# Gated delta-rule layer on 8 cores: group 3's block inversion split between GpSimd and VectorE, 31 dummy products, new instruction orders

## The chip, the cores and the metric

The kernel runs on the 8 NeuronCores of one Trainium2 chip; each core takes one half of a sequence and writes its own rows of the result. Each core has five engines that run their own instruction streams and meet at semaphores: TensorE (PE, with weight loads shown as PEld), VectorE (DVE), ScalarE (ACT), GpSimd (POOL) and SyncE (SP), which here issues all DMAs. The metric is the device time in microseconds of the slowest of the 8 cores. Before the change it is 235.57 us, the median of 3 runs (233.91 to 235.58).

## The reference

```python
xn = _layernorm(x)                                  # x: 4 sequences, 512 tokens, 256 features
qkv = _causal_dwconv_silu(xn @ qkv_w.T, conv_w)     # 16 q heads, 4 k and 4 v heads of 128; 4 taps
q = _l2norm(q) * DK ** (-0.5); k = _l2norm(k)       # k and v are shared by 4 heads
alpha = exp(log_sigmoid(xn @ gk_w.T) / 16); beta = sigmoid(xn @ b_w.T)
def step(S, (q_t, k_t, v_t, a_t, b_t)):             # over the 512 tokens, per head
    S = S * a_t
    delta = (v_t - k_t @ S) * b_t
    S = S + outer(k_t, delta)
    return S, q_t @ S
o = rmsnorm(o) * out_norm_w * silu(xn @ g_w.T)
s = o @ o_w.T
g = silu(w3q @ (sigmoid(w1q @ xn) * (w2q @ xn)))    # w1q..w3q: ternary, thresholds from mean |w|
return x + s * g
```

The listing is shortened; the steps and their order are the reference's.

## The kernel before

**Tiling.** A core works on 512 tokens in 4 chunks of 128 (`NC`), of which the last two are its own (`NQ`), and on the 16 heads in 4 groups of 4 (`HG`), numbered 0 to 3. A step is named by its stage, an index and the group: P4.2 is the projection of the fifth tile (first the k tile, then v, then four q) of group 2, Rd1.0 the state update of chunk 1 of group 0.

**Start.** PE runs `WARM` dummy products (line 803), then transposes the normalised x (XT, line 791; one half is copied by ACT, line 984, the other by DVE, line 1202). P multiplies by the weights (line 552), ACT starts the convolution (line 823), DVE adds taps (Ca, Cb, Cc, line 1004), POOL adds the last tap (Cd, line 465), ACT applies silu (H, line 841). Beside it runs the feed-forward part: ACT sums |w1|, |w2|, |w3| (Fsum, line 979), PE adds up over partitions (line 762), DVE makes thresholds and ternary weights (Fth, Ft, lines 1183 to 1193). The decays start with Zlog (log-sigmoids on DVE, line 1142).

**One group.** The gram matrix of k times the decays gives, per chunk and head, a 128 x 128 triangular matrix; DVE writes it as BP (BB, lines 1049 and 1050). SP stores the 32 x 32 diagonal blocks and loads them back so that all 64 lie over partitions (BO line 402, BI line 418), with unit matrices (EY, line 410). IV inverts them by substitution: step s of 31 is one product and one subtraction (lines 357 and 360). SP stores the inverses (SI, line 423) and loads them to their places in U (PI, line 436); DVE turns them (Lt, lines 1061 to 1064); and Lc, Ld, Le, Lf on PE (lines 644 to 680), with copies on ACT and DVE, join blocks up to 128. Then come the chunks: Ra (line 688; on DVE line 1082), Rb (line 700), Rq (709), Rc (718; on DVE Rs, line 1108), Rd (728; on DVE line 1095). SQ and QK prepare q, FN (line 487 on POOL) and FS (DVE, line 1123) normalise and gate, OT and OUT project (lines 615 and 624) into one bank that adds up over all groups.

**Order.** Nothing is scheduled at run time: `ORDER` lists for each engine, and for SP, the stages in the order in which they are issued, and `HOME` gives each use of PSUM one of 8 banks. An engine that waits holds up all that stands behind it in its row. W is a filler of two dummy products (line 799).

**The inversion's division.** POOL's step is 4 of DVE's, as the two lists say:

```python
DVE_STEPS = [(s, s + 1) for s in range(STEPS)]
POOL_STEPS = [(s, min(s + 4, STEPS)) for s in range(0, STEPS, 4)]
```

so IV0 to IV3 on POOL are steps 0 to 15. In the kernel before, groups 1 and 2 are divided so (steps 16 to 30 on DVE), and groups 0 and 3 are inverted by DVE alone. Each step waits for the one ahead of it by a count, whichever engine did that:

```python
wait(eng, sub, n, 2 * s)
eng.tensor_tensor(t, col, row, ALU.mult).then_inc(sub.sem(n), 1)
wait(eng, sub, n, 2 * s + 1)
u = blkU[p][:, 0:r, s + 1:32]
eng.tensor_tensor(u, u, t, ALU.subtract).then_inc(sub.sem(n), 1)
```

Of the kernel before, what the change touches and what calls it, by code (L numbers as in the profile page):

```python
# [68 lines left out]
def wait(eng, count, n, k):  # L69

    if n >= 0 and count.after(n, k) > 0:
# [6 lines left out]
        XT0.0 XT1.0 P0.0 Fsum0.0 P1.0 W2.0 TK.0 W7.0 P2.0 P3.0 Zlin.0 W0.0 Fsum1.0 P4.0 P5.0 G0.0 TV.0 Zsum.0  # L78
        Fsum2.0 P0.1 Zrow.0 G1.0 P1.1 P2.1 W5.0 GR.0 E0.0 E1.0 E2.0 E3.0 Fu0.0 TK.1 Fu1.0 GR.1 E0.1 E1.1 Fu2.0
        E2.1 E3.1 Fu3.0 W6.0 Fu4.0 P3.1 SQ0.0 P4.1 TV.1 P5.1 P0.2 Fu5.0 QK0.0 QK1.0 Fd0.0 SQ1.0 P1.2 Fd1.0 P2.2  # L80
        P3.2 QK0.1 TK.2 Lc0.0 E0.2 GR.2 Ld0.0 SQ0.1 E1.2 Le0.0 E2.2 E3.2 Lf0.0 P4.2 Rb0.0 SQ1.1 W4.0 Rd0.0 P5.2
        Ra1.0 P0.3 Rb1.0 QK1.1 Rd1.0 G0.1 Ra2.0 Rq2.0 Rb2.0 P1.3 P2.3 E0.3 TK.3 E1.3 Lc0.1 E2.3 Rc2.0 Rd2.0
        Ld0.1 TV.2 E3.3 GR.3 Le0.1 Rq3.0 P3.3 P4.3 Ra3.0 G1.1 Lf0.1 W3.0 P5.3 Rb0.1 TV.3 Rb3.0 Rd0.1 Rc3.0 QK0.2
        Ra1.1 G0.2 Rb1.1 QK1.2 Rd1.1 SQ0.2 Lc0.2 Ra2.1 Rq2.1 Ld0.2 Rb2.1 OT0.0 Le0.2 W1.0 G1.2 Lf0.2 QK0.3 Rb0.2
        Rd2.1 QK1.3 OT1.0 OUT0.0 OUT1.0 Rc2.1 Rd0.2 Ra3.1 Ra1.2 Rq3.1 Rb3.1 Rb1.2 Rc3.1 Rd1.2 G0.3 Ra2.2 Lc0.3
        Rq2.2 SQ1.2 Ld0.3 Rb2.2 Le0.3 Rd2.2 Lf0.3 OT0.1 OT1.1 Rb0.3 Ra3.2 Rd0.3 Rc2.2 Ra1.3 OUT0.1 Rb1.3 Rb3.2
        Rd1.3 Rq3.2 Rc3.2 Ra2.3 OUT1.1 Rb2.3 Rq2.3 Rd2.3 Rc2.3 SQ0.3 Ra3.3 OT0.2 Rq3.3 Rb3.3 OT1.2 SQ1.3 Rc3.3
# [1193 lines left out]
```

## Time and profile before

| what | us |
|---|---|
| median of 3 runs (lowest, highest) | 235.57 (233.91, 235.58) |
| the profiled execution's own time | 234.21 |
| its span on the slowest core (5), first to last instruction | 232.2 |
| busy: PE / DVE / ACT / POOL | 195.9 / 184.0 / 130.1 / 77.2 |

The rows below come from the profiled execution, most of them from core 5. Times are microseconds from the start of its span. A row of a timeline is one run of like instructions: its start, its length, engine, line, operation, result and operands, their shapes and the count; in brackets how long the engine had stood idle and what ended that. PE's times overlap a little, since matmuls are pipelined. PEclk is the clock that TensorE was granted, as a share of the full one.

### The profile page before, as it was taken

The page shows a single profiled execution, that of the slowest core. Times are in us where ns is not written, and L with a number is a line of the kernel's source. Part 1 is how long each engine was busy: PE and PEld are TensorE (multiplying, and loading weights), DVE is VectorE, ACT ScalarE, POOL GpSimd, SP SyncE. Part 2 cuts the span into 40 slices and gives each one's busy share as a digit, 9 for nine tenths or more (in the row PEclk, how much of TensorE's full clock was granted, in tenths as well). Part 3 has the DMA queues.
Part 4 walks back from the last instruction along what each step waited for, and adds up shares of the span by engine and source line. Part 5 has one row for each costly group of instructions (what it writes and reads, how often), then busy time and mean ns, then how long its engine had stood idle before and what let it go on. Part 6 is the DMA issues. An engine that isn't in the chain of part 4 may idle for free.

```text
span 232.2 us, 4381 instructions; the slowest of 8 cores (226.9 to 232.2 us)
## 1 busy us (share of the span) xinstructions
PE 195.9 (84%) x1431; PEld 139.1 (60%) x1431; DVE 184.0 (79%) x531; ACT 130.1 (56%) x303; POOL 77.2 (33%) x145
## 2 busy tenths in 40 slices
PE   7786979769756797699698979989969989999973
...
DVE  5728699999889899999699899999995972557632
...
PEclk9977999999997999999999999999997999999999
...
DMA packets 32641, 18.16 MB, mean 78 GB/s; under 512 B 26924, under 2 KB 28780, under 8 KB 32620
## 3 DMA queue, kind: packets, MB, share of 16 engines
...
q8 instruction: 11, 0.18, 0.3%
...
## 4 chain that ended last, share of the span: by engine, by line
DVE 38%; PE 26%; DMA 10%; POOL 7%; issue 7%; ACT 6%; SPq 3%; DVEq 0%; ACTq 0%; POOLq 0%
DVE blkt L357 9%; DVE blkU L360 5%; PE bank L624 4%; PE bank L700 4%; PE bank L552 4%; DMA blkB<-diag 4%; DVE cacc L1004 3%; DVE xall L360 3%; DMA diag<-BP 3%; POOL blkt L357 2%; PE bank L709 2%; POOL xall L360 2%; PE bank L718 2%; DMA xall<-in_x 2%; PE bank L728 2%
## 5 line engine op out<-in xcount | busy, mean ns | idle before, releaser
L1004 DVE SCALAR_TENSOR_TENSOR cacc<-bank,cwt,cacc 128x256 f32<-128x256 f32 (+3 forms) x56 | 32.7, 593 | 9.3 <-ACT cacc L823 8.4
L552 PE MATMUL bank<-xnT,wt 128*128 128x259 f32 (+1 forms) x96 | 34.0, 491 | 3.8 <-DVE raws L1197 1.4
L552 PEld LDWEIGHTS bank<-xnT,wt 128*128 128x128 f32 x96 | 17.9, 197 | 12.8 <-issue 7.6
L465 POOL TENSOR_TENSOR cacc<-cacc,last_tap 128x256 f32<-128x256 f32 x16 | 11.6, 725 | 31.3 <-DVE cacc L1004 31.3
L841 ACT ACTIVATE QT<-cacc 128x256 f32<-128x256 f32 x16 | 6.6, 412 | 19.4 <-POOL cacc L465 18.7
L823 ACT ACTIVATE cacc<-bank,cwt 128x256 f32<-128x256 f32 (+1 forms) x24 | 13.1, 547 | 4.7 <-PE bank L552 4.4
L1108 DVE SCALAR_TENSOR_TENSOR outs<-outs,eG,bank 128x128 f32<-128x128 f32 x32 | 8.9, 341 | 8.6 <-PE bank L718 8.5
L563 PE MATMUL bank<-wg,xnT 128*128 128x512 f32 x32 | 15.1, 595 | 0.2 <-ACT U L889 0.2
L624 PE MATMUL bank<-wot,outs 128*128 128x256 f32 x64 | 14.6, 379 | 0.0
L357 DVE TENSOR_TENSOR blkt<-blkU,blkB 128x126 f32<-128x126 f32 (+22 forms) x46 | 12.7, 276 | 2.1 <-DMA blkB<-diag 0.7
L487 POOL TENSOR_TENSOR fo<-fx,nhalf 128x8 f32<-128x8 f32 x4 | 6.6, 1639 | 21.7 <-DVE fx L1115 21.7
L360 DVE TENSOR_TENSOR xall<-xall,blkt 128x126 f32<-128x126 f32 (+22 forms) x46 | 12.1, 264 | 1.6
L624 PEld LDWEIGHTS bank<-wot,outs 128*128 128x128 f32 x64 | 11.9, 190 | 2.4 <-issue 0.7
L507 POOL COPY T<-T 32x512 f32<-32x512 f32 x4 | 2.4, 599 | 32.4 <-DVE T L1061 32.4
L360 DVE TENSOR_TENSOR blkU<-blkU,blkt 128x126 f32<-128x126 f32 (+22 forms) x46 | 11.8, 257 | 1.6
L357 DVE TENSOR_TENSOR blkt<-xall,c 128x126 f32<-128x126 f32 (+22 forms) x46 | 11.8, 256 | 1.2
L357 POOL TENSOR_TENSOR blkt<-xall,c 128x126 f32<-128x126 f32 (+14 forms) x16 | 5.6, 352 | 17.9 <-DMA c<-diag 16.9
L1123 DVE SCALAR_TENSOR_TENSOR outs<-outs,fo,SG 128x128 f32<-128x128 f32 x32 | 9.0, 346 | 1.9 <-POOL fo L487 1.8
L907 ACT ACTIVATE w<-bank,rk 128x512 f32<-128x512 f32 x8 | 5.5, 688 | 7.9 <-PE bank L700 7.9
L930 ACT ACTIVATE sq<-outs 128x128 f32<-128x128 f32 x32 | 9.4, 303 | 0.4 <-DVE outs L1108 0.3
L945 ACT ACTIVATE outs<-bank,wv 128x512 f32<-128x512 f32 x8 | 5.5, 690 | 7.4 <-PE bank L615 7.3
L803 PE MATMUL bank<-zb 128*128 128x512 bf16 x26 | 8.5, 508 | 1.3 <-POOL zb L526 1.3
...
## 6 DMA issues: line engine op xcount, KB each, us to landing
...
```

The lines of the kernel that those rows point to most:

```text
L357: eng.tensor_tensor(t, col, row, ALU.mult).then_inc(sub.sem(n), 1)
L360: eng.tensor_tensor(u, u, t, ALU.subtract).then_inc(sub.sem(n), 1)
L465: pool.tensor_tensor(a, a, last_tap[t % 2][:, :], ALU.add).then_inc(C["tapped"].sem(n), 1)
L552: mm = pe.matmul(bank("P", t, n)[:, 0:SEQ - lo], wt[:, t, kk, :], xnT[:, kk, lo:SEQ], start=(kk == 0), stop=(kk == KD - 1))
L563: mm = pe.matmul(bank("G", i, n)[:, :], xnT[:, kk, c * P:(c + 1) * P], wg[:, kk, :], start=(kk == 0), stop=(kk == KD - 1))
L624: mm = pe.matmul(total[:, i * D:(i + 1) * D], OT[i % 2][:, h * P:(h + 1) * P], wot[:, h, :], start=(n == 0 and i == 0 and h == 0), stop=(n ...
L700: mm = pe.matmul(b[:, h * P:(h + 1) * P], heads(U[p], c)[:, h, :], rhs, start=True, stop=True)
L823: act.activation(cacc[t % 2][:, 0:w - lo], b[:, lo:w], ACT.Identity, scale=cwt[:, n, t, 3:4]).then_inc(C["raw"].sem(n), 1)
L930: last = act.activation(sq[:, h * P:(h + 1) * P], OB[:, i * CW + h * P:i * CW + (h + 1) * P], ACT.Square, accum_out=so[p][:, HG * i + h:HG ...
L1004: dve.scalar_tensor_tensor(a, b, cwt[:, n, t, 3 - d:4 - d], a, ALU.mult, ALU.add).then_inc(C["conv"].sem(n), 1)
L1108: last = dve.scalar_tensor_tensor(o, o, eG[:, j:j + 1], bank("Rc", c, n)[:, h * P:(h + 1) * P], ALU.mult, ALU.add)
L1123: last = dve.scalar_tensor_tensor(o, o, fo[:, HG * i + h:HG * i + h + 1], SG[n][:, i * CW + h * P:i * CW + (h + 1) * P], ALU.mult, ALU.mult)
```

## The change

Group 3 is divided as groups 1 and 2 are: POOL gets IV0.3 to IV3.3 (steps 0 to 15), DVE keeps IV16.3 to IV30.3. `WARM` goes from 26 to 31. All five rows of `ORDER` and the banks in `HOME` are written anew; but for group 3's steps each row has the same stages as before, at other places. The computation is the same.

```diff
-WARM = 26
+WARM = 31
 FILL = 2
...
-        SK.3 Rk1.1 Cd3.3 Cd4.3 Rk0.2 Rk1.2 Rk2.1 Tc.2 Cd5.3 FN.0 Tc.3 Rk0.3 FN.1 Rk2.2 Rk1.3 Rk2.3 FN.2 FN.3""",
...
+        Cd2.3 Cd3.3 Rk0.2 Rk1.1 Rk2.1 Rk1.2 Cd4.3 FN.0 Tc.2 IV0.3 IV1.3 IV2.3 IV3.3 Cd5.3 FN.1 Rk0.3 Rk2.2 Tc.3
+        Rk1.3 Rk2.3 FN.2 FN.3""",
```

Three places of the new orders, as instructions. The first is ACT at the start of the program: L984 copies half of x's transpose, L823 starts a convolution, L979 are the sums of |w1|, |w2| (`raws`) and |w3| (`w`).

```order
 L811 UNCONDITIONAL_BRANCH
-L984 ACT_TABLE_LOAD
+L979 ACT_TABLE_LOAD
+L979 ACTIVATE BP,sums<-raws 128x1408
 L984 COPY xnT<-bank 128x512
-L823 ACTIVATE cacc<-bank,cwt 128x512
-L979 ACTIVATE BP,sums<-raws 128x1408 x2
+L979 ACTIVATE BP,sums<-raws 128x1408
+L823 ACTIVATE cacc<-bank,cwt 128x512
+L979 ACTIVATE BP,sums<-w 128x1280
+L823 ACTIVATE cacc<-bank,cwt 128x512
 L841 ACT_TABLE_LOAD
```

The sum of |w1| has moved ahead of the copy, that of |w2| ahead of the first convolution. PE at the same place: L803 are the dummy products, L791 the transposes, L762 the totals of the sums, L552 the projections (two products each), L799 a filler.

```order
-L803 MATMUL bank<-zb 128x512 x26
-L791 MATMUL bank<-cs,xall 128x128 x8
-L552 MATMUL bank<-xnT,wt 128x512 x2
+L803 MATMUL bank<-zb 128x512 x31
+L791 MATMUL bank<-cs,xall 128x128 x4
+L799 MATMUL bank<-zb 128x512 x2
+L791 MATMUL bank<-cs,xall 128x128 x4
 L762 MATMUL bank<-sums,cs 128x1
+L552 MATMUL bank<-xnT,wt 128x512 x4
+L799 MATMUL bank<-zb 128x512 x2
+L552 MATMUL bank<-xnT,wt 128x259 x2
```

The total of |w1| stood between the two projections of 512 columns and now stands ahead of both. The last place is DVE around step 16 of group 3, of before and then of the changed kernel: L357 and L360 are steps 15, 16 and 17 by their shapes (128x128, 128x135, 128x126), L1123 the gating FS1.0, L1095 the state update Rd2.1, L1023 the sums of SQ0.2; `sub1` is the count of group 3's steps.

```order
L357 TENSOR_TENSOR blkt<-xall,c 128x128 [waits sub1]
L360 TENSOR_TENSOR xall<-xall,blkt 128x8x16 [waits sub1]
L1123 SCALAR_TENSOR_TENSOR outs<-outs,fo,SG 128x128 [waits gate,nf]
L1123 SCALAR_TENSOR_TENSOR outs<-outs,fo,SG 128x128 x3
L357 TENSOR_TENSOR blkt<-xall,c 128x135 [waits sub1]
L360 TENSOR_TENSOR xall<-xall,blkt 128x9x15 [waits sub1]
```

```order
L1023 TENSOR_REDUCE qn<-bank 128x4 [waits sq]
L1123 SCALAR_TENSOR_TENSOR outs<-outs,fo,SG 128x128 [waits gate,nf]
L1123 SCALAR_TENSOR_TENSOR outs<-outs,fo,SG 128x128 x3
L1095 SCALAR_TENSOR_TENSOR w<-w,eGC,bank 128x128 [waits s1,oq1,su1]
L1095 SCALAR_TENSOR_TENSOR w<-w,eGC,bank 128x128 x3
L357 TENSOR_TENSOR blkt<-xall,c 128x135 [waits sub1,sub0]
L360 TENSOR_TENSOR xall<-xall,blkt 128x9x15 [waits sub1]
```

The steps 0 to 15 are gone from DVE's row, SQ0.2 and Rd2.1 stand ahead of step 16, and step 16 waits for a count that POOL now raises.

## Rows read from the trace of the kernel before

**Rows 1.** The span in 40 slices, core 5: busy tenths, and the granted clock
```profile
PE   7786979769756797699698979989969989999973
...
DVE  5728699999889899999699899999995972557632
...
PEclk9977999999997999999999999999997999999999
```

**Rows 2.** Timeline of PE, core 5: start, us, engine, line, operation, count, idle before
```profile
1.30 8.54 PE L803 MATMUL bank<-zb 128*128 128x512 bf16 x26 [1.30 <-POOL zb L526]
...
13.79 3.63 PE L552 MATMUL bank<-xnT,wt 128*128 128x512 f32 x4 [0.87 <-DVE xnT L1202]
...
19.86 3.07 PE L552 MATMUL bank<-xnT,wt 128*128 128x512 f32 x4
...
173.73 1.64 PE L709 MATMUL bank<-w,QT 128*128 128x128 f32 x8 [1.85 <-DVE outs L1108]
...
182.82 1.15 PE L644 MATMUL bank<-T,BP 128*64 128x64 f32 x32
```

**Rows 3.** One microsecond, core 5: each engine's busy time, PEclk, DMA share, GB/s
```profile
14.00:15.00 1.00, 1.00 (x2) 0.48 (x3) 0.00 (x0) 0.00 (x0) 0.92 (x2) 0.50 1.02 320
```

**Rows 4.** Timeline of PE, core 2: its first projection
```profile
12.87 1.96 PE L552 MATMUL bank<-xnT,wt 128*128 128x512 f32 x4 [0.88 <-DVE xnT L1202]
```

**Rows 5.** Timeline of ACT: the first and the last row of two sums
```profile
18.10 1.37 ACT L979 ACTIVATE BP<-raws 128x1408 f32<-128x1408 f32 x1
...
20.94 0.19 ACT L979 ACTIVATION_READ_ACCUMULATOR BP<-raws 128x1 f32 x1
```

**Rows 6.** DMA issues by line: count, KB, us to landing
```profile
raws<-in_w1t SPq DMA_DIRECT2D x1, 704.0 KB, 7.6
```

**Rows 7.** Timeline of SP: DMA issues at 4 us and around 140 us
```profile
4.45 0.43 SPq L444 DMA_DIRECT2D raws<-in_w1t  x1
...
136.45 0.38 SPq L423 DMA_DIRECT2D tri_d<-blkU  x1
140.10 1.91 SPq L436 DMA_DIRECT2D U<-tri_d  x4
...
146.06 1.07 SPq L418 DMA_DIRECT2D c<-diag  x2
```

**Rows 8.** Spans by core: the fastest
```profile
core 2: 226.9 us, clock 0.967
```

**Rows 9.** Timeline of DVE, core 5: start of the kernel, groups 2 and 3
```profile
23.69 2.32 DVE L1004 SCALAR_TENSOR_TENSOR cacc<-bank,cwt,cacc 128x511 f32<-128x511 f32 x3 [0.30 <-ACT cacc L823]
...
29.27 0.28 DVE L1142 COPY softplus<-bank 128x128 f32<-128x128 f32 x1
...
114.82 1.53 DVE L1004 SCALAR_TENSOR_TENSOR cacc<-bank,cwt,cacc 128x511 f32<-128x511 f32 x2 [2.10 <-ACT cacc L823]
...
126.41 1.17 DVE L357 TENSOR_TENSOR blkt<-blkU,blkB 128x135 f32<-128x135 f32 x1
...
150.80 0.18 DVE L357 TENSOR_TENSOR blkt<-xall,c 128x31 f32<-128x31 f32 x1
...
163.00 0.29 DVE L357 TENSOR_TENSOR blkt<-xall,c 128x135 f32<-128x135 f32 x1
...
172.37 0.18 DVE L360 TENSOR_TENSOR xall<-xall,blkt 128x16 f32<-128x16 f32 x1
```

**Rows 10.** Timeline of POOL, core 5: first and last steps of groups 1 and 2
```profile
71.97 0.24 POOL L357 TENSOR_TENSOR blkt<-xall,c 128x31 f32<-128x31 f32 x1 [16.91 <-DMA c<-diag]
...
91.88 0.46 POOL L360 TENSOR_TENSOR xall<-xall,blkt 128x128 f32<-128x128 f32 x1
...
110.15 0.24 POOL L357 TENSOR_TENSOR blkt<-blkU,blkB 128x31 f32<-128x31 f32 x1 [4.68 <-DMA blkB<-diag]
...
125.73 0.46 POOL L360 TENSOR_TENSOR blkU<-blkU,blkt 128x128 f32<-128x128 f32 x1
...
126.70 0.71 POOL L465 TENSOR_TENSOR cacc<-cacc,last_tap 128x256 f32<-128x256 f32 x1
```

More of the change, by code:

```diff
@@ L77 @@
     pe="""
[L78 to L87, printed above, removed]
@@ new lines @@
+        XT0.0 W2.0 XT1.0 Fsum0.0 P0.0 P1.0 W4.0 P2.0 Fsum1.0 P3.0 Zlin.0 TK.0 P4.0 G0.0 P5.0 P0.1 W6.0 Zsum.0
+        G1.0 Zrow.0 Fsum2.0 P1.1 P2.1 TK.1 GR.0 E0.0 E1.0 E2.0 E3.0 Fu0.0 Fu1.0 GR.1 E0.1 W7.0 E1.1 E2.1 TV.0
+        E3.1 P3.1 Fu2.0 W0.0 Fu3.0 P4.1 TV.1 Fu4.0 QK0.0 Fu5.0 P5.1 P0.2 SQ0.0 Fd0.0 P1.2 QK1.0 SQ1.0 P2.2 Fd1.0
+        E0.2 QK0.1 TK.2 E1.2 Lc0.0 SQ0.1 SQ1.1 Ld0.0 GR.2 E2.2 Le0.0 E3.2 P3.2 Lf0.0 Rb0.0 P4.2 TV.2 Rd0.0 P5.2
+        Ra1.0 P0.3 Rb1.0 QK1.1 Rd1.0 P1.3 Ra2.0 P2.3 Rq2.0 Rb2.0 G0.1 E0.3 Rc2.0 Lc0.1 E1.3 Rd2.0 E2.3 E3.3
@@ new lines @@
+        Ld0.1 TK.3 P3.3 Le0.1 Ra3.0 GR.3 P4.3 P5.3 Rb3.0 Lf0.1 Rq3.0 G1.1 Rb0.1 W3.0 Rd0.1 Rc3.0 QK0.2 Ra1.1
+        G0.2 SQ0.2 Rb1.1 G1.2 Lc0.2 Rd1.1 OT0.0 Ld0.2 Ra2.1 TV.3 Rq2.1 W5.0 Rb2.1 Le0.2 Rd2.1 OUT0.0 Lf0.2 Ra3.1
+        QK1.2 SQ1.2 Rb0.2 OT1.0 Rq3.1 Rd0.2 QK0.3 Ra1.2 Rc2.1 OUT1.0 Rb3.1 Rb1.2 QK1.3 Rc3.1 Rd1.2 G0.3 Ra2.2
+        Lc0.3 Rq2.2 Rb2.2 Ld0.3 Rd2.2 Le0.3 Rc2.2 Lf0.3 OT0.1 OT1.1 Rb0.3 Ra3.2 Rd0.3 Rq3.2 Ra1.3 OUT0.1 Rb1.3
+        Rb3.2 Rd1.3 Rc3.2 SQ0.3 Ra2.3 OUT1.1 Rb2.3 Rq2.3 Rd2.3 SQ1.3 Rc2.3 Ra3.3 OT0.2 Rq3.3 Rb3.3 OT1.2 W1.0
```

66 lines of the change are left out of this document (33 added, 33 removed).

## Prediction

> **What bounds the kernel now.** I read the per-core spans first, then the slices of the page, then the timelines of PE and DVE, and last the two other engines and SP at the places that the order moves. In the slices [rows 1] DVE is at eight or nine tenths from the sixth slice (29 us) to the thirtieth (174 us), with one dip to six near 112 us; after 180 us it falls to five and less while PE stands at nine. So there are three stages: a start up to about 29 us in which no engine is full, a long stretch limited by VectorE, and a tail of some 45 us limited by TensorE's own work. The tail begins at Lc0.3, the first product that reads the inverted blocks of head group 3: it starts at 182.82 [rows 2], and from there PE hardly pauses until the last output product.
>
> The start shows where time lies idle. PE's P0.0, the first projection, starts at 13.79 and takes 3.63 us [rows 2], at a granted clock of 0.5 [rows 3], which is the lower of its levels (1.2 of 2.4 GHz); on core 2 the same four products ran at full clock in 1.96 [rows 4]. P1.0 then starts only at 19.86, because the total of |w1| (Fsum0.0) stands ahead of it and ScalarE begins those absolute sums at 18.10 [rows 5], behind its copy for P0.0, although w1 was issued at 4.45 and landed 7.6 us later, at 12.05 [rows 6, 7]. Core 2, which had the faster P0.0, ended first of all, after 226.9 us [rows 8]. That is one case, but it says that a lead of some microseconds at the start is not lost later.
>
> **The change, part by part.** Times below for the changed kernel are on the scale of this trace.
>
> *A, the start.* ScalarE now takes the sum of |w1| first: 12.05 plus 1.37 and a short readout gives 13.6 (both sums with their readouts took from 18.10 to 21.1 before, 1.5 each). Its copy of transposed x comes behind it, and VectorE's copy behind the two thresholds that wait for PE's total: about 14.3, plus 0.7, so P0.0 starts at 15.2 instead of 13.79, a loss of 1.4. The five more dummy products, at the 0.33 us of the 26 there (8.54 us [rows 2]), fill up to 1.6 us of the gap that PE has between 9.84 and the transposes, and two filler products stand between the transposes. If that holds the clock, P0.0 ends at 15.2 + 1.96 = 17.2 (before: 17.42), and P1.0 follows at once instead of at 19.86. VectorE's first convolution then begins at 17.8 (0.6 us of ScalarE between), about as before, but the second, which began at 23.69, begins right behind it at 20.1; two more short ones follow, and the log-sigmoids (29.27 [rows 9]) come at 24.7: 4.6 us earlier. On the way to the first B blocks some of it goes, since ScalarE's table loads stay; I count 4.2. If P0.0 still runs at half clock it ends 1.7 us later, and all behind it, so 2.4 are left. Seven of the eight cores had the slow P0.0, and the slowest core sets the time. Ends: 0 (the wait for w1 eats it) and 4.2; I take 3.3, between the two cases that rows show.
>
> *B, VectorE's long stretch.* Its set of instructions between the start and group 2's second half is the same, so a lead passes through. Two dents change: the wait of 2.10 us at 114.82 [rows 9] was for ScalarE behind an add on GpSimd (Cd4.2) that stood behind the first steps of group 2's inversion and now stands ahead of them. And the division at 126.41 took 1.17 instead of 0.29, while GpSimd ran an add from 126.70 to 127.41 [rows 9, 10]. Against that, the transposes Lt.1 now can be reached before their data has come back. I take 1.0 gained at the start of IV16.2 (125.4 instead of 126.41); ends 0 and 2.4.
>
> *C, group 3's inversion.* VectorE loses the steps 0 to 15, 32 instructions between 150.80 and 163.00 [rows 9], some 9 of these 12.2 us, as three other stages of about 1 us stand between them. GpSimd does them instead, and the time of this chain, not VectorE's load, is what the tail waits for. From IV16.2 to the last step of group 2, T: 10.0 us before (126.41 to 136.4, when SP stores them [rows 7]), less 0.9 for the long division, plus 3.4 for Ra3.0, GR.3 and two B blocks that now stand inside: T = 125.4 + 12.5 = 137.9. The other two B blocks follow, and SP then issues: store of group 2 (SI.2), BO.3, PI.2, BI.3. PI.2 waits for the store, 3.65 us (136.45 to 140.10), issues for 1.91, and the blocks of group 3 land 4 to 5 us after BI.3's issue [rows 7]: T + 11.0 = 148.9, against 150.80 for the first step before. GpSimd's first half of group 2 took 110.15 to 126.19 [rows 10], 16.0, with two adds of 0.7 and one scaling of 1.0 in it: 13.7 alone. VectorE's second half is 163.00 to 172.55 [rows 9] with one state update in it: 8.5. With 1.0 for collisions and 0.2 for the handover: 148.9 + 13.7 + 1.0 + 0.2 + 8.5 = 172.3, against 172.55: 0.25 gained, in which B's 1.0 is already spent. From there to Lc0.3 nothing is shorter (store, load, two transposes), so the halving itself gains next to nothing: the chain is as long, it only runs on another engine.
>
> The collisions are not in the trace at this place: VectorE's gating products FS0.0 and FS1.0, eight instructions with two operands in SBUF, now run beside GpSimd. At least: none, as group 2's half ran beside a busy VectorE with no stretch to be seen. At most: eight waits for one instruction of the other, 0.46 [rows 10], 3.7. I take 1.0, near the lower end, because the rows of group 2 are the nearest.
>
> The 1.17 us of VectorE's division at 126.41, against 0.29 for the same kind [rows 9], ended when GpSimd's add did [rows 10]. The Trainium skill, SBUF — State Buffer, section "SBUF: two separate sides", has it that the two engines share one pair of ports, which an instruction with two SBUF inputs holds for its whole length while the other blocks. By that rule nearly every one of the eight products would hold up a step of GpSimd, and C would lose about 2 us where I put 1.0.
>
> *The wait that takes the place.* VectorE's step 16 of group 3 now waits for GpSimd's step 15. Queued behind it are Ra3.1, Ra1.2, QK1.2, Rs2.1, Rs3.1, Rd1.2 and Lt.3; PE waits for Ra3.1 at Rb3.1. PE has thirteen groups of products, of about 1 us each, between Rd2.1 and Rb3.1 in its row, so the 8.5 us are covered there. What then is late is Lc0.3 itself: PE has Ra2.2 done 2 to 3 us before the blocks are back.
>
> *D, the clock ahead of the tail.* Before, PE stood still for 1.85 us until 173.73 [rows 2], and in the slice behind it the page's clock falls to 7 tenths [rows 1]; 0.3 of that slice's 5.8 us, 1.7, is the most that it can have cost. The dent was hidden, as Lc0.3 waited for the blocks anyway. The new pause lies directly ahead of Lc0.3, and what a low clock costs there is paid. Ends: 0 and 1.7; I take 0.9, the middle, as the old pause had about the new one's length.
>
> *Sum.* −3.3 − 0.25 + 0.9 = −2.65. The profiled execution ran 234.21 with a span of 232.2: 231.6. The three runs lie at 233.91, 235.57 and 235.58, so the profiled one is 1.36 under the median and 0.3 above the lowest; I add 0.5 and forecast **232.1 us**, 1.5% below the median. Its own range, from the ends above: 228.5 to 236.
>
> **The rivals.**
> *The tail was waiting for VectorE, not for the blocks.* Then the 9 us that leave VectorE count: the pause of 1.85 and the 1.7 of slow clock behind it go as well, and the start gives its 4.2: 7.75 in all, so 226.5 + 0.5 = 227.0. For it: VectorE's slices stand at nine up to 174 us. Against it: step 30 of group 3 still ends about where it did, by C.
> *The start doesn't do what it says.* P0.0 stays at half clock, the wait for w1 costs what P1.0's gains, and new waits in the orders take the rest: 234.21 + 0.5 = 234.7, no change. For it: seven cores out of eight had the slow P0.0. Against it: P1.0 no longer waits for ScalarE in any case.
> *GpSimd's half is the slow one.* Its place is IV0.3 to IV3.3. Group 1's half took from 71.97 to 92.34, 20.4 us [rows 10], with the things that stood in between. If group 3's takes that, instead of 14.7, each microsecond goes straight through VectorE's wait to Lc0.3: +5.7, so 237.8, slower. It decides from 17.4 us on (no gain) and costs over 1% from 19.7 on. Against it: in the new row nothing stands between the sixteen steps, while adds that waited for VectorE stood in group 1's.
>
> **How the numbers follow.** Forecast 0.45, first rival 0.18, second 0.20, third 0.17. A measurement of this kernel can tell about 1%, 2.4 us, from no change. Of the forecast's 0.45, 0.31 lies below 233.2 and 0.14 within 1%. Faster: 0.31 + 0.18 = 0.49; within 1%: 0.14 + 0.20 = 0.34; slower: 0.17. The range of 227.5 to 237.5 holds the forecast, the second rival and parts of the others; below it lies about half of the first, above it some of the third.
>
> **What would show it right or wrong.** The start is right if P1.0 follows P0.0 directly, and Zlog0.0 starts near 25 us; it is wrong if P0.0 starts after 16 us or the log-sigmoids after 28. C is right if GpSimd's steps 0 to 15 of group 3 take 14 to 16 us without a break, VectorE stands idle ahead of step 16 and Lc0.3 starts where step 30 plus some 10 us puts it. The whole is wrong if VectorE's lead at the first B blocks is gone by Lt.1, or if PE reaches Lc0.3 after the blocks are there: then the first rival holds. A low clock in the slices right behind Lc0.3 would show D.

## The result and the profile after

The changed kernel takes 237.61 us, the median of 7 runs (236.50 to 239.31), against 234.97 for the kernel before beside it (7 runs, 233.91 to 235.58). The ratio is 1.014, with a 95% interval of 1.0106 to 1.0173: slower, where the forecast was 232.1. Ratios, here and below, leave out a slower state that some executions of any kernel here fall into; that leaves three of the five runs of `before_with_lead` and three of the six of `both_leads`. The changed kernel's profiled execution took 237.46 with a span of 235.7 us on core 7, the slowest; so most rows below are core 7's.

The page of the changed kernel, the span in 40 slices of 5.9 us ([rows 1] has the same lines of before):

```profile
PE   7939899498489997789959899999969999999973
...
DVE  4706898999799899999869999676685974377532
...
PEclk9985979979956999999988999999997999999999
```

VectorE's dip to six near 112 us has become one in the next slice, at 118 to 124 us, and between 147 and 171 us, where the sixteen steps were taken away, it stands at 6 7 6 6. The third slice of PE fell from 8 to 3, and the fourth slice of its clock is 5 where it was 7.

The start on PE, core 7, as in [rows 2], and further down Rb3.1 (line 700) and the tail's first product, Lc0.3:

```profile
12.48 0.60 PE L791 MATMUL bank<-cs,xall 128*128 128x128 f32 x4
16.53 0.58 PE L762 MATMUL bank<-sums,cs 128*128 128x1 f32 x2 [3.44 <-ACT BP L979]
18.12 6.23 PE L552 MATMUL bank<-xnT,wt 128*128 128x512 f32 x8 [1.01 <-DVE xnT L1202]
...
176.97 2.04 PE L700 MATMUL bank<-w,U 128*128 128x128 f32 x8 [2.36 <-DVE w L1082]
...
185.99 1.15 PE L644 MATMUL bank<-T,BP 128*64 128x64 f32 x32 [0.15 <-DVE T L1062]
```

P0.0 and P1.0 stand together now (eight products in one row), as the order said; but they start at 18.12 after PE had stood 3.44 us for ScalarE's sum of |w1|, and they take 6.23 us, where two times 1.96 [rows 4] had been hoped for. Single microseconds of the same core show the clock (columns as in [rows 3], the number behind POOL's is PEclk):

```profile
15.00:16.00 1.00, 0.00 (x0) 0.00 (x0) 0.00 (x0) 0.99 (x1) 0.00 (x0) 1.00 1.03 372
...
18.00:19.00 1.00, 0.88 (x1) 0.50 (x2) 0.96 (x2) 0.31 (x2) 0.00 (x0) 0.50 0.83 303
```

PE stands idle at 15 us with the full 2.4 GHz granted, and runs its first projection at the lower 1.2 GHz. What it waited for is on ScalarE, core 7:

```profile
13.71 1.28 ACT L979 ACT_TABLE_LOAD   x1 [13.71 <-DMA raws<-in_w1t]
15.01 1.38 ACT L979 ACTIVATE BP<-raws 128x1408 f32<-128x1408 f32 x1
```

The table load, which in the kernel before had nothing to wait for, now stands behind the wait for w1. The remaining rows that the prediction spoke of, VectorE first, core 7 ([rows 9] has those of before):

```profile
30.36 0.28 DVE L1142 COPY softplus<-bank 128x128 f32<-128x128 f32 x1
...
33.82 1.91 DVE L1193 SCALAR_TENSOR_TENSOR ffn_low<-raws,thr,outs 128x1408 bf16<-128x1408 f32 x1
...
41.88 1.07 DVE L1177 CAST rowp<-rest 128x128 bf16<-128x128 f32 x1
...
121.38 0.70 DVE L1061 STREAM_TRANSPOSE T<-U 32x512 f32<-32x512 f32 x1 [1.73 <-DMA U<-tri_d]
...
161.24 1.92 DVE L1123 SCALAR_TENSOR_TENSOR outs<-outs,fo,SG 128x128 f32<-128x128 f32 x4
...
166.69 0.73 DVE L357 TENSOR_TENSOR blkt<-xall,c 128x135 f32<-128x135 f32 x1 [2.50 <-POOL xall L360]
...
175.49 0.19 DVE L360 TENSOR_TENSOR xall<-xall,blkt 128x16 f32<-128x16 f32 x1
```

GpSimd, core 7, group 3's first and last step and two of the casts (as [rows 10]):

```profile
33.10 1.15 POOL L522 CAST ffn_low<-xall 128x512 bf16<-128x512 f32 x1
...
41.66 1.20 POOL L524 TENSOR_TENSOR xall<-xall,ffn_low 128x512 f32<-128x512 f32 x1
...
152.53 0.24 POOL L357 TENSOR_TENSOR blkt<-xall,c 128x31 f32<-128x31 f32 x1 [0.76 <-issue]
...
166.13 0.46 POOL L360 TENSOR_TENSOR xall<-xall,blkt 128x128 f32<-128x128 f32 x1
```

The log-sigmoids start at 30.36, the steps 0 to 15 run without a break from 152.53 to 166.6, VectorE waits 2.50 us for them, and its half ends at 175.7.

One core is not the kernel, so the same points were read on all 8 cores of the profiled executions. "Predicted" is the lead over the kernel before that the prediction had at that point (up to the B blocks for a full clock; from IV16.2 on with the 3.3 us that its sum takes for the start), "lead" is the difference of the two means:

```
mean of 8 cores, us            before   after    lead   predicted
P0.0 starts (L552)               13.7    16.5    -2.8      -1.4
P1.0 ends                        22.6    22.0     0.6
Zlog0.0 starts (L1142)           29.1    28.3     0.8       4.6
last B block of group 0 ends     50.1    50.9    -0.8       4.2
IV16.2 starts                   125.0   126.6    -1.6       4.3
group 3, step 0 starts          149.4   149.8    -0.4       5.2
group 3, step 30 ends           171.1   173.1    -2.0       3.55
Lc0.3 starts (L644)             180.9   183.3    -2.4       3.55
last output product ends        226.2   229.0    -2.8       2.65
```

The lead that the start should have given is not there at 50 us, and the kernel is behind from then on.

### The profile page after: what moved, and what is told of

Read it like the earlier page. It is cut to its first block, busy times and chain, and to the rows that moved or that the text cites. A ratio compares the mean times of both kernels' runs of the same rounds, so it can differ in the third digit from the quotient of the medians.

```text
span 235.7 us, 4394 instructions; the slowest of 8 cores (231.3 to 235.7 us)
## 1 busy us (share of the span) xinstructions
PE 201.8 (86%) x1436; PEld 143.5 (61%) x1436; DVE 177.9 (75%) x499; ACT 130.1 (55%) x303; POOL 90.6 (38%) x177
## 4 chain that ended last, share of the span: by engine, by line
PE 33%; DVE 24%; DMA 12%; POOL 11%; issue 10%; SPq 5%; ACT 4%; DVEq 0%; POOLq 0%; ACTq 0%
PE bank L552 6%; DVE blkt L357 5%; PE bank L624 4%; PE bank L700 4%; POOL xall L360 4%; DMA raws<-in_w1t 4%; POOL blkt L357 4%; PE bank L563 3%; DVE blkU L360 3%; DVE cacc L1004 2%; DMA U<-tri_d 2%; PE bank L728 2%; DMA blkB<-diag 2%; DVE xall L360 2%; PE bank L688 2%
## 5 line engine op out<-in xcount | busy, mean ns | idle before, releaser
L552 PE MATMUL bank<-xnT,wt 128*128 128x259 f32 (+1 forms) x96 | 34.9, 498 | 2.1 <-DVE xnT L1202 1.0
L465 POOL TENSOR_TENSOR cacc<-cacc,last_tap 128x256 f32<-128x256 f32 x16 | 11.6, 725 | 48.5 <-DVE cacc L1004 48.3
L552 PEld LDWEIGHTS bank<-xnT,wt 128*128 128x128 f32 x96 | 18.5, 206 | 12.5 <-issue 9.2
L357 POOL TENSOR_TENSOR blkt<-xall,c 128x126 f32<-128x126 f32 (+14 forms) x32 | 11.3, 354 | 14.6 <-DMA c<-diag 11.7
L563 PE MATMUL bank<-wg,xnT 128*128 128x512 f32 x32 | 16.2, 632 | 0.0
L823 ACT ACTIVATE cacc<-bank,cwt 128x256 f32<-128x256 f32 (+1 forms) x24 | 13.0, 547 | 4.3 <-PE bank L552 4.1
L841 ACT ACTIVATE QT<-cacc 128x256 f32<-128x256 f32 x16 | 6.7, 416 | 14.0 <-POOL cacc L465 12.5
L357 DVE TENSOR_TENSOR blkt<-blkU,blkB 128x126 f32<-128x126 f32 (+22 forms) x46 | 11.7, 255 | 1.9 <-DMA blkB<-diag 0.8
L360 POOL TENSOR_TENSOR xall<-xall,blkt 128x126 f32<-128x126 f32 (+14 forms) x32 | 12.1, 377 | 2.5
L360 DVE TENSOR_TENSOR blkU<-blkU,blkt 128x126 f32<-128x126 f32 (+22 forms) x46 | 11.7, 255 | 1.6
L773 PE MATMUL bank<-ffn_low 128*128 128x256 bf16 x72 | 11.8, 329 | 0.4 <-ACT PTpre L873 0.4
L1123 DVE SCALAR_TENSOR_TENSOR outs<-outs,fo,SG 128x128 f32<-128x128 f32 x32 | 9.9, 372 | 2.8 <-POOL fo L487 2.5
L773 PEld LDWEIGHTS bank<-ffn_low 128*128 128x128 bf16 x72 | 8.3, 117 | 4.7 <-issue 2.1
L1082 DVE SCALAR_TENSOR_TENSOR w<-bank,nG,Vn 128x128 f32<-128x128 f32 x24 | 6.7, 344 | 5.6 <-PE bank L688 5.5
L357 DVE TENSOR_TENSOR blkt<-xall,c 128x135 f32<-128x135 f32 (+14 forms) x30 | 8.0, 268 | 3.2 <-POOL xall L360 2.5
```

Source lines behind the costliest of these rows:

```text
L465: pool.tensor_tensor(a, a, last_tap[t % 2][:, :], ALU.add).then_inc(C["tapped"].sem(n), 1)
L552: mm = pe.matmul(bank("P", t, n)[:, 0:SEQ - lo], wt[:, t, kk, :], xnT[:, kk, lo:SEQ], start=(kk == 0), stop=(kk == KD - 1))
L563: mm = pe.matmul(bank("G", i, n)[:, :], xnT[:, kk, c * P:(c + 1) * P], wg[:, kk, :], start=(kk == 0), stop=(kk == KD - 1))
L773: mm = pe.matmul(bank("Fu", m, 0, w)[:, 0:OWN], w12[w][:, kk, m * P:(m + 1) * P], parts[a][:, kk, :], start=(kk == 0 and a == 0), stop=(kk ...
L823: act.activation(cacc[t % 2][:, 0:w - lo], b[:, lo:w], ACT.Identity, scale=cwt[:, n, t, 3:4]).then_inc(C["raw"].sem(n), 1)
L1123: last = dve.scalar_tensor_tensor(o, o, fo[:, HG * i + h:HG * i + h + 1], SG[n][:, i * CW + h * P:i * CW + (h + 1) * P], ALU.mult, ALU.mult)
```

## The experiments

All numbers are ratios to the kernel before, measured on the same chip in the same batch, with their 95% intervals. In the first four kernels a line number may be 2 lower than in the others. No kernel leaves out part of the computation.

**The start alone, and the rest alone.** `old_start` has the five rows of before's order, `WARM` 26 included, up to about group 0's B blocks, and the changed kernel's from there; `new_start` is the opposite, without the division.

```diff
# old_start, against the changed kernel (ACT's row)
-Fsum0.0 XT0.0 Fsum1.0 P0.0 Fsum2.0 P1.0 H0.0
+XT0.0 P0.0 Fsum0.0 Fsum1.0 H0.0 P1.0 TK.0
...
# new_start, against the kernel before (ACT's row)
-XT0.0 P0.0 Fsum0.0 Fsum1.0 H0.0 P1.0 TK.0
+Fsum0.0 XT0.0 Fsum1.0 P0.0 Fsum2.0 P1.0 H0.0
```

> The orders of before up to group 0's B blocks (with 26 dummy products), the changed kernel's orders behind them. The changed kernel is 2.6 us slower than before by the medians. Theory start (all of the loss comes from the new start, whose lead of 4.2 never came): the time is that of before, 235.0, and in the trace every point from BB3.0 to Lc0.3 stands within 0.5 us of before. Theory chain (the loss comes at group 3's divided inversion, 23.3 us from its first step to its last against 21.7, and in what leads to its blocks): only the 0.8 us that the core mean of BB3.0 is late comes back, 236.8.

> The mirror image: the changed kernel's start (31 dummy products, its orders up to group 0's B blocks), before's orders behind them, group 3 inverted by VectorE alone. Theory start: 237.6, as slow as the changed kernel. Theory chain: BB3.0 is 0.8 us late in the core mean and stays so, 235.8.

`old_start`: 1.0085 [1.0056, 1.0114]. So the new start makes up about half a per cent of the 1.4, hardly more than the two intervals can tell apart, and 0.85% is lost with the old one too. In the means of the profiled executions the last output product comes 2.5 us behind before; 0.6 of these are there at the last B block of group 0, where VectorE's row is still that of before, and 1.2 at IV0.0 (59.5 against 58.3), behind the place where the two orders meet. `new_start`: 1.013 [1.0088, 1.0173], and it doesn't tell what the start is worth: where the old and the new orders meet, VectorE waited 3.27 us for PE among the B blocks (core 5), and IV0.0 starts at 62.5 in the mean of the cores, against 58.3 before. It shows one thing: these 4.2 us at IV0.0 are 3.9 at the last output product (230.1 against 226.2). A delay ahead of group 0's inversion passes through.

**The division alone, and the change without it.**

```diff
# division_only, against the kernel before
-    (DVE) IV0.3 IV1.3 IV2.3 Ra2.1 IV3.3 ... IV14.3 IV15.3 FS1.0 IV16.3
+    (DVE) Ra2.1 Ld0.2 Ld1.2 FS1.0 IV16.3
-    (POOL) Tc.2 Cd5.3 FN.0 Tc.3
+    (POOL) Tc.2 Cd5.3 FN.0 IV0.3 IV1.3 IV2.3 IV3.3 Tc.3
...
# no_division and undivided_again, against the changed kernel: IV0.3 to IV15.3 return
# to DVE's row between Rd1.1 and IV16.3; no_division moves Rd2.1 behind IV19.3,
# undivided_again puts QK0.2 SQ0.2 FS1.0 ahead of IV9.3 and Rd2.1 right behind it
```

> Before, with nothing changed but the division: steps 0 to 15 of group 3 on GpSimd, behind FN.0 in its row. Theory chain: from the blocks' landing 14.2 on GpSimd, 0.1 of handover and 9.0 on VectorE, 23.3 against 21.7, so Lc0.3 comes 1.6 us later, and up to 0.8 of low clock behind PE's longer pause: 236.6 to 237.4. Rival (VectorE's load sets the tail): the 9 us that leave its row bring Lc0.3 forward and the time falls by 2 us or more, to 233 or less. Theory start: no change, 235.0.

> The changed kernel, but steps 0 to 15 of group 3 go back to VectorE, between the stages that stand ahead of step 16 now. Theory chain: from the first step to the last 21.7 us as before, plus 1.4 for QK0.2 and SQ0.2, which now stand inside: 23.1 against 23.3, so about the changed kernel's time, 237.4, and the pause of VectorE ahead of step 16 is gone. Rival (VectorE's load sets the tail): the 9 us of steps come back on its row and the time is 241 or more. Theory start: as the changed kernel, 237.6, whatever the division does.

> The changed kernel with steps 0 to 15 of group 3 on VectorE again, but with QK0.2, SQ0.2, FS1.0 and Rd2.1 kept at the time at which they run in the changed kernel (by step 10), since in the first undivided run PE stood 6.8 us waiting for Rd2.1. Theory chain: the first step starts 2.0 later than on GpSimd, since VectorE is busy when the blocks land, and the last ends at 175.3 in the core mean against 173.1; PE loses nothing else, so Lc0.3 comes 2.2 later than in the changed kernel and the time is near 239.8: in the new orders the division gains about 2 us, in the old ones it loses 2 to 3. Rival (the first undivided run was slow because of VectorE's load as such): 242 again.

`division_only`: 1.0139 [1.0093, 1.0185]. GpSimd's half and VectorE's wait, core 5:

```profile
165.09 0.46 POOL L358 TENSOR_TENSOR xall<-xall,blkt 128x128 f32<-128x128 f32 x1
```

```profile
165.65 0.30 DVE L355 TENSOR_TENSOR blkt<-xall,c 128x135 f32<-128x135 f32 x1 [9.25 <-POOL xall L358]
```

VectorE stands 9.25 us ahead of step 16, so what was taken from it is only waited for. In the mean of the cores the chain from step 0 to step 30 takes 23.9 us against 21.8 before, and it is 4.9 us instead of 3.8 from the issue of the store (SI.3) to that of the load (PI.3). In the old orders the division alone loses 1.4%. In the new orders it doesn't: `no_division` is at 1.0349 [1.0306, 1.0392], but there PE stood waiting for Rd2.1, which I had placed too late (core 0):

```profile
170.80 2.04 PE L686 MATMUL bank<-w,KT 128*128 128x512 f32 x2 [6.78 <-DVE w L1093]
```

so `undivided_again` was made, with Rd2.1 earlier: 1.0268 [1.0201, 1.0335]. By the ratios, of three runs here, the division gains some 1.3% where the orders are made for it. Another placing of the sixteen steps might make that less.

**The table load.** One activation of a single column is put at the head of ScalarE's program, so that the automatic table load stands in front of it and not behind the wait for w1.

```diff
+act.wait_ge(s_init, 3)
+act.activation(sq[:, 0:1], sums[:, 0:1], ACT.Abs).then_inc(s_early, 1)
+act.wait_ge(s_early, 1)
 run("act", dict(
...
# table_fillers: besides, fillers on PE
-XT0.0 W2.0 XT1.0 Fsum0.0 P0.0 P1.0
+XT0.0 W2.0 XT1.0 W8.0 W9.0 Fsum0.0 W10.0 P0.0 P1.0
```

> The changed kernel with one more ScalarE activation of one element at the start, so that its table is loaded while w1 is still on its way; in the changed kernel the load of 1.28 stands behind the wait for w1. Both theories: P0.0 starts 1.3 us earlier, 15.2 in the core mean against 16.5. Theory lead (a lead at the start is not lost, my argument A): BB3.0, step 16 of group 2 and the end come 1.0 to 1.3 earlier, 236.4. Theory rest (the orders behind the B blocks set the time by themselves, as the run with the old start suggests): the lead is gone by step 0 of group 0 or at the latest by step 16 of group 2, and the time stays at 237.6.

> As before, the early table, and three more fillers of two dummy products on PE: two between the transposes and the total of |w1|, one between that and P0.0. If the fall of the clock in front of P0.0 comes of PE's idle time there, P0.0 and P1.0 run at full clock, 3.9 for the eight products against 5.1 to 6.2, and the log-sigmoids start 2.5 us earlier than in the changed kernel, near 25.8. Theory lead: the end comes 2.0 to 2.5 earlier, 235.3. Theory rest: 237.6.

`early_table`: 0.9974 [0.9939, 1.0009]. With this one activation the loss of 1.4% is gone. (Its profiled execution, 232.40 us, is the fastest of its ten, whose median is 234.96; so the later points of its trace are kinder than its time.) ScalarE on core 1:

```profile
0.72 1.28 ACT L986 ACT_TABLE_LOAD   x1 [0.72 <-PEq L1272]
2.02 0.20 ACT L986 ACTIVATE sq<-sums 128x1 f32<-128x1 f32 x1
11.72 1.38 ACT L979 ACTIVATE BP<-raws 128x1408 f32<-128x1408 f32 x1 [9.50 <-DMA raws<-in_w1t]
```

P0.0 starts at 14.7 in the mean (16.5 in the changed kernel), and not all cores then have the same clock. The eight products on core 1 and on core 4:

```profile
14.63 3.67 PE L552 MATMUL bank<-xnT,wt 128*128 128x512 f32 x8 [1.01 <-DVE xnT L1202]
```

```profile
14.95 5.25 PE L552 MATMUL bank<-xnT,wt 128*128 128x512 f32 x8 [1.00 <-DVE xnT L1202]
```

Cores 0, 1, 2, 5 and 7 ran them at the full clock, cores 3, 4 and 6 at the half one. P1.0 ends at 18.3 in the mean of the five and 20.3 in that of the three; their last output products end at 224.3 and 226.1. Of 2.0 us of lead 1.7 arrive, within one execution. `table_fillers` gives the full clock to all eight cores (P1.0 ends at 18.8 in the mean, 19.4 on the last), yet takes 0.9994 [0.9962, 1.0025]: the last B block comes at 47.8, 2.3 us ahead of before, but IV16.2 at 125.2, 0.2 behind it. The fillers' lead got lost between those two places, in waits of VectorE for transfers: between the last B block and IV16.2 it waits 4.3 us for the loads of blocks and inverses (mean of the cores), before 0.4. That execution, 236.29 us, is also 1.4 above the median of its runs. So full clock at the start is not shown to be worth anything in the time.

**GpSimd's casts, and a load beside the inverses.** The changed kernel had also moved the casts Zx0 to Zx2 (lines 522 and 524) behind Cd2.0 and Cd3.0; `casts_back` puts them back, on top of `early_table`. `wg1_moved` moves besides a load of 512 KB out from between the store and the load of group 1's inverses.

```diff
# casts_back, POOL's row
-Cd2.0 Cd3.0 Zx0.0 Zx1.0 Zx2.0 Cd4.0 Cd5.0 Zc.0 Zx3.0 Zx4.0
+Zx0.0 Zx1.0 Zx2.0 Cd2.0 Cd3.0 Zx3.0 Zx4.0 Cd4.0 Cd5.0 Zc.0
...
# wg1_moved, SP's row
-SI.0 PI.0 Rows.3 ... SI.1 Wg.1 PI.1
+SI.0 PI.0 Wg.1 Rows.3 ... SI.1 PI.1
```

> The changed kernel with the early table, and GpSimd's first ten stages in before's order: the split of x (Zx0 to Zx2) ahead of Cd2.0 and Cd3.0 again, Zx3 and Zx4 ahead of Cd4.0. With the early table the log-sigmoids start 3.7 us ahead of before in the core mean, but BB3.0 ends only 1.9 ahead; of the 1.8 between, about 0.9 are longer VectorE instructions (the ternary weights of w2, 3.8 us against 2.8) while GpSimd runs those casts, and 0.9 are idle time. Theory sharing (the casts lengthen VectorE's instructions): the casts run at 15 to 18 us, the ternary weights of w2 take 2.8 again, BB3.0 ends 0.9 earlier and so does the end: about 234.0, ratio 0.993 to 0.995. Rival (the lost time is idle time that waits for ScalarE and PE, and fills up whatever VectorE gains): BB3.0 at 48.2 as with the early table alone, 234.8, ratio 0.997.

> The kernel of casts_back, and on SP the load of group 1's gate weights (Wg.1, 512 KB) behind PI.0 instead of between the store of group 1's inverses and their load. In casts_back BB3.0 ends 3.9 us ahead of before in the core mean, but step 16 of group 2 only 2.1 ahead: at Lt.1 VectorE waits 1.7 us for those inverses. Theory (Wg.1 between store and load holds the inverses up): PI.1 is issued 0.6 to 1 us earlier and lands without 512 KB beside it, the wait at Lt.1 falls under 0.5, step 16 of group 2 starts 1.0 to 1.5 earlier, and the end too: the core mean falls by about 1 us, 233, ratio 0.995 or less. Rival (the store and the way back through memory take this long by themselves, or the lead is lost in the next wait): the wait at Lt.1 stays above 1.2, or step 16 is earlier and the end is not; 234, ratio 1.000.

`casts_back`: 1.0001 [0.9969, 1.0033]. VectorE's same instructions as above, core 5:

```profile
27.67 1.69 DVE L1193 SCALAR_TENSOR_TENSOR ffn_low<-raws,thr,outs 128x1408 bf16<-128x1408 f32 x1
...
35.69 0.23 DVE L1177 CAST rowp<-rest 128x128 bf16<-128x128 f32 x1
```

The cast of line 1177 takes 0.23 instead of 1.07, and in the mean of the cores the last B block ends at 46.2: 3.9 us ahead of before, where 4.2 was predicted. But at IV16.2 only 2.1 of them are left: VectorE waits 1.7 us (mean) at Lt.1 for the inverses of group 1, and the forecast gain in time did not come. With `wg1_moved` that wait is 1.1, between the theory's 0.5 and the rival's 1.2; but with the load unmoved it is anything from 0.4 us (`early_table`) to 2.1 (`table_fillers`), so what the load is worth here isn't shown. IV16.2 starts 2.8 and the last output product ends 2.3 us ahead of before, in the fastest of its twelve runs (231.19). The time: 0.9978 [0.9944, 1.0013], no difference that can be measured. Over the runs the mean of the eight cores' spans fell by 1.4 us (230.3 to 228.9), but their spread rose (standard deviation 1.4 us before, 2.0 here), and the slowest core sets the time: 232.4 and 231.6 in the mean of the runs.

**Four orders that answer to the rivals and to the forecast's own start.**

```diff
# blocks_first, against the changed kernel, SP's row
-SI.2 BO.3 PI.2 BI.3
+SI.2 BO.3 BI.3 PI.2
...
# gate_weights_ahead, early_table with
-BI.3 SI.3 Wg.3 PI.3
+BI.3 Wg.3 SI.3 PI.3
...
# before_with_lead: the kernel before with WARM = 31 and
-(PE)  XT1.0 P0.0 Fsum0.0 P1.0
+(PE)  XT1.0 W8.0 P0.0 P1.0 Fsum0.0
-(ACT) XT0.0 P0.0 Fsum0.0 Fsum1.0 H0.0 P1.0
+(ACT) XT0.0 P0.0 Fsum0.0 P1.0 H0.0 Fsum1.0
-(DVE) Cc0.0 Fth0.0 Ft0.0 Ca1.0 Cb1.0 Cc1.0
+(DVE) Cc0.0 Ca1.0 Cb1.0 Cc1.0 Fth0.0 Ft0.0
...
# both_leads: gate_weights_ahead with P0.0 P1.0 ahead of Fsum0.0 on PE,
# XT0.0 ahead of Fsum0.0 and P0.0 ahead of Fsum1.0 on ACT, and Ca0.0 to Cc1.0 ahead
# of Ft0.0 on DVE; W2.0 behind XT1.0 (PE), Fth0.0 behind Cc0.0 (DVE)
```

> The changed kernel with one pair exchanged on SP: the load of group 3's blocks (BI.3) ahead of the load of group 2's inverses (PI.2). In the changed kernel the blocks come 9.6 us behind BB3.3 in the core mean, before 8.4. Theory chain (group 3's inversion sets the tail from its first step on): the first step comes 1.2 to 1.4 earlier and so does Lc0.3, 236.4. Rival (Lt.2 comes 2 us later, and VectorE with all that stands behind it in its row, so that step 16 waits for VectorE and not for GpSimd): no gain or a loss, 237.6 to 238.5.

> The changed kernel with the early table, and on SP the load of group 3's gate weights (Wg.3, 512 KB) ahead of the store of its inverses instead of between that and their load. In the changed kernel the transposes Lt.3 start 5.6 us behind the load's issue in the core mean, before 4.4. Theory: the 512 KB share the DMA engines with the inverses; without them Lt.3 and Lc0.3 come up to 1.2 earlier, and the time is 0.5 to 1.2 under that of the early table alone, near 234. Rival (Lt.3 waits in VectorE's row behind Rs3.1 and Rd1.2, which wait for PE): no change, 234.9.

> Before, with a short start: P1.0 ahead of the total of |w1| on PE, on ScalarE its convolution ahead of the silu H0.0, on VectorE the second convolution ahead of the thresholds, 31 dummy products and one filler in front of P0.0 to keep the clock. All else as before. P0.0 at 13.8 at full clock, P1.0 done at 18 to 19 instead of 22.6 in the core mean. Theory lead: 2 to 4 us of it reach BB3.0, and as much the end: 231 to 233. Theory rest: the lead is gone by step 0 of group 0, because something else feeds the B blocks, and the time is 234.5 to 235.

> The kernel of gate_weights_ahead, with both projections ahead of the total of |w1|: P0.0 and P1.0 wait for the transposes alone, ScalarE copies x first and then sums |w1|, VectorE's thresholds stand behind the first convolution. P0.0 near 13.7 at full clock, P1.0 done near 17.7 against 19.0 with the early table. Theory lead: the log-sigmoids come up to 1.3 earlier, near 24.3, and the end as much: 233 to 234. Rival (what was gained at P1.0 waits for w1's thresholds or for ScalarE instead, as in before_with_lead, where 5.5 us at P1.0 were 1.6 at the log-sigmoids): no change against gate_weights_ahead.

`blocks_first`: 1.0234 [1.019, 1.0278]. Lt.2 now waits for the later load, and the chain that follows is to be read on two engines, VectorE and then GpSimd, core 0:

```profile
152.58 0.70 DVE L1061 STREAM_TRANSPOSE T<-U 32x512 f32<-32x512 f32 x1 [5.97 <-DMA U<-tri_d]
```

```profile
153.34 0.60 POOL L507 COPY T<-T 32x512 f32<-32x512 f32 x1 [3.50 <-DVE T L1061]
153.91 0.23 POOL L357 TENSOR_TENSOR blkt<-xall,c 128x31 f32<-128x31 f32 x1
```

Group 3's blocks were there early, but its first step stands behind Tc.2 (line 507) in GpSimd's row, and Tc.2 behind Lt.2: step 0 starts at 151.8 in the mean, 2.0 later than in the changed kernel. `gate_weights_ahead`: 1.0007 [0.9972, 1.0043], and here the rival held. The load beside them does hold up the inverses of group 3: without it they have landed 4.3 us after PI.3's issue (mean; 3.8 to 5.2 on the cores), with it 5.5 in `early_table` (4.7 to 6.1). But from that issue to Lt.3 it is 5.5 us as against 5.6, and on no core does Lt.3 wait for them; it stands behind Rs3.1 (line 1108), which waits for PE, and Rd1.2 (line 1095). VectorE, core 0:

```profile
175.63 1.12 DVE L1108 SCALAR_TENSOR_TENSOR outs<-outs,eG,bank 128x128 f32<-128x128 f32 x4 [3.01 <-PE bank L718]
176.67 1.11 DVE L1095 SCALAR_TENSOR_TENSOR S<-S,eGC,bank 128x128 f32<-128x128 f32 x4
177.71 0.69 DVE L1061 STREAM_TRANSPOSE T<-U 32x512 f32<-32x512 f32 x1
```

`before_with_lead`: 0.9932 [0.9914, 0.995], 233.38 us, the median of its three runs, against 234.84 beside it: the lowest ratio of the study and the only one whose interval lies below 1, so faster than both. PE on core 7:

```profile
13.41 3.67 PE L552 MATMUL bank<-xnT,wt 128*128 128x512 f32 x8 [0.44 <-DVE xnT L1202]
...
21.00 1.09 PE L581 MATMUL bank<-cs,KT 128*128 128x128 f32 x4 [2.60 <-DVE nthr L1183]
```

All eight products run at the full clock, P1.0 ends 5.5 us earlier (17.1), and PE then waits 2.60 us for the thresholds' stage on VectorE; 1.6 us of lead are left at the log-sigmoids and at the last B block, 1.0 at IV16.2 and 0.3 at the last output product of the profiled execution. That is less than the theory of the lead took and more than the other did, and the time lies between the two forecasts. `both_leads` puts the same idea into the new orders: P1.0 ends at 17.2, the log-sigmoids start at 27.6, and the time is 1.0149 [1.0075, 1.0223], from runs of 236.6, 236.8 and 239.9 us. It is a miss. On core 1 VectorE now makes w1's ternary weights (Ft0.0, lines 1191 and 1193, 2.7 us) behind the second convolution, from 20.82 on; in `gate_weights_ahead` it made them from 15.05 on, while it waited for P0.0. Which of the other moves costs what is open.

## Why the prediction was wrong, step by step

**A, the start, is the step that failed:** 3.3 us gained were taken, 0.8 lost were measured (mean of the cores, last B block). The prediction had ScalarE take the sum of |w1| as soon as w1 is there, "12.05 plus 1.37 and a short readout gives 13.6", and said that "ScalarE's table loads stay". The order listing shown above has the table load move with the first activation, from L984 to L979, and I did not ask what it then waits behind. It starts at 13.71 on core 7 and not at 0.72, and pushes the sum by 1.28 us. (On this core, the slowest, w1 itself landed only at 13.64; 12.2 is the mean of the cores, near the 12.05 taken, so the rest of its delay is core 7's own.) This makes PE's pause longer, P0.0 and P1.0 then run at half clock, and eight products take 6.23 instead of 3.67 us (5.5 in the mean); the 1.7 us that the prediction set aside for a half clock were for P0.0 alone. Both signs that it gave for a wrong start came: P0.0 after 16 us and log-sigmoids after 28, in the means. `early_table` shows this cause: with it removed, the log-sigmoids start at 25.4 (predicted 24.7, changed kernel 28.3), and the ratio goes from 1.014 to 0.9974.

The Trainium skill, ScalarE: Activation LUTs, section "What ACT_TABLE_LOAD costs", counts about 1283 ns for the load itself and has it as an instruction of ScalarE's own; the trace agrees with 1.28 us, in the row of line 979 above.

A second part of A was in no sum: GpSimd's casts. From the log-sigmoids to the last B block VectorE took 21.0 us before, 22.6 in the changed kernel and 22.8 in `early_table`, and 21.3 in `casts_back`; that this reaches the time is not shown, as `casts_back` is at 1.0001. VectorE's instructions stretch where GpSimd's casts and adds run beside them (the row of line 1177 ends at 42.95, GpSimd's subtraction of line 524 at 42.86). The Trainium skill, SBUF — State Buffer, section "SBUF: two separate sides", describes a pair of ports that VectorE and GpSimd lock against each other for a whole instruction; these two rows agree with it.

**B is the second step that failed:** 1.0 gained was taken between the start and IV16.2, 0.9 lost were measured. The dent that was to go did go (VectorE's waits for ScalarE at line 1004 between IV30.1 and IV16.2 fell from 1.19 to 0.19 us in the mean). But the sentence "the transposes Lt.1 now can be reached before their data has come back" had no price, and has one: 1.39 us in the changed kernel (1.73 on core 7), 0.02 before. A lead of VectorE neither makes nor mends it, since the store begins at VectorE's own last step: VectorE reaches Lt.1 7.8 us after IV30.1's end (8.9 before), and the inverses are there after 9.1 (8.0 before). With a lead of 1.9 us at the B blocks `early_table` waits 0.4, as store and load take 8.1 there; in `casts_back` they take 9.3 and the wait is 1.7, in `table_fillers` 9.5 and 2.1. So half of this wait is the new row's, which has less work between the two places, and half the transfer's; why the transfer takes 8 to 9.5 us I did not find out. With the other waits for loads VectorE stands 2.4 us between the last B block and IV16.2, before 0.4.

**C was right, and is no gain by itself.** From IV16.2 to step 30 of group 2 it took 12.2 us (12.5 predicted), from there to group 3's first step 11.1 (11.0), and that chain 23.3 (23.4): GpSimd's half 14.2 (13.7 and 1.0 for collisions), the handover 0.1, VectorE's half 9.0 (8.5). The collisions fell on VectorE's side: FS1.0 took 1.92 us for four products (core 7, line 1123) instead of 1.13, which its wait for step 16 hid, and the first product of step 16 took 0.73 instead of 0.29, with GpSimd's add L465 beside it. GpSimd itself lost 0.0 to 0.2 us against the same steps of group 2 in the kernel before (28 intervals between neighbours, cores 0, 3, 5 and 7); the half is over 13.7 because what the prediction took off for the adds was too much. FS0.0, which began 0.53 us ahead of step 0, took 1.25 us on core 7. The 2 us that the prediction worked out from the ports' rule of the Trainium skill (SBUF — State Buffer, section "SBUF: two separate sides") did not come: it was VectorE that waited.

One sentence of C missed: that VectorE's wait is covered on PE by "thirteen groups of products". VectorE stands 2.50 us ahead of step 16 on core 7, and PE, done with those groups, stands 2.36 us ahead of Rb3.1 (1.15 to 2.37 on the eight cores). Behind Rb3.1 come Rc3.1 on PE, then Rs3.1, Rd1.2 and Lt.3 on VectorE. On cores 0, 4, 5 and 7 Lt.3 follows Rd1.2 with no wait for the inverses; on the other four it waits 0.6 to 1.5 us for them. So the two ways to Lc0.3 end within 1.6 us of each other. That isn't new: before, Lt.3 had no such wait on four cores, and 0.3 to 0.5 us of it on the others.

**D had its place wrong.** 0.9 was taken; from Lc0.3 to the last output product it was 45.6 us on each of the eight cores against 45.3, 0.3 lost. That isn't the clock: the page of the profile has it at 9 tenths in the slice of Lc0.3, and the stretch takes 45.6 us with the new orders of the tail whether group 3 is divided (`old_start`) or not (`undivided_again`), and 45.3 with the old ones, divided too (`division_only`). The pause lay ahead of Rb3.1 and not, as predicted, directly ahead of Lc0.3, which on core 7 came 0.15 us behind Ra2.2. Behind Rb3.1 the clock does fall, on cores 0, 4, 5 and 7. Core 4 at QK1.3 and Rc3.1, and core 1 at the same products:

```profile
178.00:179.00 1.00, 1.00 (x4) 0.48 (x3) 0.00 (x0) 1.00 (x6) 0.00 (x0) 0.50 0.55 87
```

```profile
176.00:177.00 1.00, 1.00 (x9) 0.78 (x8) 0.00 (x0) 1.00 (x5) 0.00 (x0) 1.00 0.13 38
```

From Rb3.1 to the end of Rd1.2 it is 7.6 to 7.8 us on those four cores and 6.2 on the others, and on the same four the inverses lay ready 0.2 to 1.6 us ahead of Lt.3 (1.2 on core 7): 0.4 us in the mean of the eight. Nor was the old dent hidden on every core: [rows 2] show Lc0.3 on core 5 behind PE's own products, without a wait.

**The sum.** Of the 5.40 us between the lead predicted and measured at the end, A makes 4.06, B 1.89, the way from step 30 to Lc0.3 0.49 (0.2 as the inverses land later, 0.3 by the low clock), and C and D give back 0.43 and 0.61. The rival that came nearest, "the start doesn't do what it says", had the right place and even "the wait for w1", but forecast no change: the loss of the start came on top of B's wait. The first rival fell with VectorE's 9.25 us of standing in `division_only`, which changed nothing for the better; the slow GpSimd half fell with 14.2 us, and that its 237.8 is the number nearest to 237.61 is luck.

**What stays open.** Why kernels with the new orders spread more between cores (standard deviation 1.5 to 2.5 us, against 1.1 to 1.6 with the old orders behind the B blocks, `new_start` and `division_only` among them, so it goes with these orders rather than with the start or the division); it keeps most of a mean lead of 1.4 us in `wg1_moved` from showing in the time. Whether the uneven waits for transfers make it (0.4 to 2.9 us at Lt.1 on the cores of the changed kernel) was not tried. And why the old orders lose 1.4% by a division from which the new ones gain 1.3%: the chain being 2.1 us longer at the old place is shown, the new orders' share was not taken apart further. Nor is it shown where the 0.85% of `old_start` arise, in which the start has no part.
